# Local softmax attention with negated scores, squares and sums split by kind, and the rotation of q moved behind the clip

## The chip, the cores and the metric

The kernel runs on one core of a Trainium2 chip, as one program. The metric is the device time of one execution in microseconds. Times of instructions come from the hardware profiler's trace of one execution.

## The reference, cut to what matters

The whole is an AdaLN block over 4096 tokens of 256 features: a layer norm with modulation, a ratio attention of 16 heads, a residual, a second norm, and then a feed-forward part of two layers on two sequences of 2048. Each of these layers holds a local softmax attention and a gated MLP. The change lies in the local attention, which is:

```python
h = shift_token(x)
q, k, v = split(h @ wqkv)                      # 8 heads of 64 columns each
q, k = l2norm(q) * q_scale, l2norm(k) * k_scale
q = q * cos * scale + rotate_half(q) * sin * scale
k = k * cos / scale + rotate_half(k) * sin / scale
sim = einsum(q * 8, [k of the window before, k of this window])   # windows of 128 tokens
sim = where(mask, -max_float, sim)
out = softmax(sim) @ [v before, v]
x = x + out @ wo
```

l2norm divides a head's 64 columns by the larger of their norm and 1e-12.

## The kernel before

The kernel has six stages: constants, the projection of the ratio attention, the ratio attention, its closing with the second norm, the two layers (`window_attention`, then `gated_mlp`, in a hardware loop of two rounds), and a last one that transposes and stores. Between stages all engines meet.

`window_attention` handles 4096 tokens as 32 blocks of 128 tokens, which lie on the 128 partitions. Every engine has its own program, written out by hand: a function `turn(x, before, ahead)` that is called block by block, in which x is the block whose scores are made, `before` the block in front of it and `ahead` the one after it. Work on the three is interleaved. Four turns make one round of a hardware loop; first and last blocks are written out. Engines meet only through semaphores, and each engine takes its instructions in the order of its turn.

In one turn TensorE (PE) does, in this order: scores(x, 0) and scores(x, 1) (L1037; 0 and 1 are two groups of four heads), between them project(ahead, 0) and project(ahead, 1) (L1016: q and k of the next block), turn_probs(before, 1) (L1048, transposes of the probabilities), values(before, 0) (L1061), project(ahead, 2) (v), turn_probs(x, 0), values(before, 1), turn_qk(ahead) (L1027, transposes of normalized q and k), output(before) (L1073). turn_qk waits for `normed` (L1213 on VectorE) and for `p_kept` (keep_probs(x, 0), L1149 on ScalarE), since both kinds of transposes use the same PSUM tile, ps_t.

VectorE (DVE) does mask_scores(x, 0) (L1223), invert(before, 1) (L1236, a reciprocal of four sums), maximum(x, 0) (L1228, and its sign change L1230), tables(ahead, 0) (L1192 and L1193: q by the cosine and by the sine table), mask_scores(x, 1), invert(x, 0), tables(ahead, 1), rotate_q(ahead) (L1198, L1199), sums(ahead) (L1204, and the clip L1206), normalize(ahead) (L1213), maximum(x, 1), keep_k(ahead) (L1218), keep_f1(before) (L1240).

ScalarE (ACT) does softmax(x, 0) (L1142, four Exp with their sums), keep_probs(before, 1), square(ahead) (L1120), norms(ahead) (L1125 and L1128: logarithm and exponential that make 1/norm), keep_v(ahead) (L1132), keep_probs(x, 0), keep_out(before) (L1155), keep_q(ahead) (L1136), softmax(x, 1).

GpSimd (POOL) does probs(before, 1) (L980: exponentials times the reciprocal), stage and scale for block x + 2 (L958, L959, L967), probs(x, 0), rotate_k(ahead) (L974, L975). Two small table loads a block come through SyncE's queue.

The order in VectorE's turn that the change touches:

```python
mask_scores(x, 0, mask)
if before:
    invert(before, 1)
maximum(x, 0)
...
    tables(ahead, 1)
    rotate_q(ahead)
    sums(ahead)
    normalize(ahead)
maximum(x, 1)
```

Of the kernel before, what the change touches and what calls it, by code (L numbers as in the profile page):

```python
# [5 lines left out]
ALU = mybir.AluOpType  # L6
# [6 lines left out]
P = 128  # L13
# [43 lines left out]
ONE = 1  # L57
# [3 lines left out]
CLOSE = ("w_loaded o_loaded0 o_loaded1 pair_a pair_b o_ready y_done gate_done x_ready x_kept mean_done cen_ready "  # L61
    "sq_ready var_done ln_done rstd_ready norm_done out_ready zeroed").split()
WINDOW = ("w_loaded masks_loaded tab0 tab1 cleared staged0 staged1 scaled0 scaled1 projected squared sums clipped lnd "
    "rinv v_kept sind rot_q rot_k normed qk_turned q_kept k_kept scored masked mx_done maxed exped "
    "recip probs p_turned p_kept valued o_kept outp f1_ready").split()
MLP = ("w_loaded staged0 staged1 mean_done cen_ready sq_ready var_done ln_done rstd_ready norm_done h_ready "
    "g_done a_done gelu_done hidden out_done f0_ready").split()
# [802 lines left out]
def window_attention(nc, a, c, s, weights, layer, f0, f1):  # L870


    with ExitStack() as t:
# [4 lines left out]
            return t.enter_context(nc.psum_tensor("wa_" + name, shape, F32))  # L878

        KINDS, HALF = 2, FD // 2  # L880
        QW = KINDS * INNER
        PAIRS = INNER // P
        HG = FH // 2
        w, wo, qk_scale = weights.qkv, weights.out, weights.qk_scale
# [3 lines left out]
        sn = sb("sn", [P, 2, KINDS, FD])  # L888
        masks = sb("masks", [P, 3, 2 * P])
        hst = sb("hst", [P, 2, DH, P])  # L890
        sq = sb("sqs", [P, QW])
        ss = sb("ss", [P, 2 * FH])
        lns = sb("lns", [P, 2 * FH])
        rn = sb("rn", [P, 2 * FH])
# [4 lines left out]
        kT = sb("kT", [P, PAIRS, 2, P])  # L899
        vv = sb("vv", [P, VRING, INNER])  # L900
        sm = sb("sm", [P, 2, HG, 2 * P])
        mx = sb("mx", [P, 2, HG])
        nmx = sb("nmx", [P, 2, HG])
        pr = sb("pr", [P, 2, HG, 2 * P])
        den = sb("den", [P, 2, HG])
        rden = sb("rden", [P, 2, HG])
# [97 lines left out]
        def _(pe):  # L1004
            def project(x, n):

                if n == 0:
                    pe.wait_ge(s[f"staged{x.par}"], x.half * 2 + 2 + ONE)

                    pe.wait_ge(s["squared"], x.b + ONE)  # L1010
                    if not (isinstance(x.b, int) and x.b < 2):
                        pe.wait_ge(s["f1_ready"], x.b - 2 + ONE)
                elif n == 2:
                    pe.wait_ge(s["v_kept"], x.b + ONE)
                for k in range(DH):
                    mm = nc.tensor.matmul(ps_p[:, n, :], hst[:, x.par, k, :], w[:, k, n * INNER:(n + 1) * INNER],  # L1016
                                          start=(k == 0), stop=(k == DH - 1))
                mm.then_inc(s["projected"], 1)
# [47 lines left out]
            def output(x, ahead):  # L1066

                pe.wait_ge(s["o_kept"], x.b + 1 + ONE)
                if ahead:
                    pe.wait_ge(s["squared"], ahead.b + 1 + ONE)  # L1070
                for m in range(DH):
                    for y in range(PAIRS):
                        mm = nc.tensor.matmul(ps_p[:, 0, m * P:(m + 1) * P], wo[:, y, m * P:(m + 1) * P], oT[:, y, :],  # L1073
                                              start=(y == 0), stop=(y == PAIRS - 1))
                mm.then_inc(s["outp"], 1)
# [37 lines left out]

        @block.scalar
        def _(act):
            def square(x):

                act.wait_ge(s["sind"], x.b * KINDS + KINDS + ONE)
                act.wait_ge(s["sums"], x.b + ONE)
                nc.scalar.activation(sq[:], ps_p[:, 0:KINDS, :], ACT.Square).then_inc(s["squared"], 1)  # L1120

            def norms(x):

                act.wait_ge(s["clipped"], x.b + 1 + ONE)
                nc.scalar.activation(lns[:], ss[:], ACT.Ln).then_inc(s["lnd"], 1)  # L1125
                act.wait_ge(s["lnd"], x.b + 1 + ONE)
                act.wait_ge(s["normed"], x.b + ONE)
                nc.scalar.activation(rn[:], lns[:], ACT.Exp, scale=-0.5).then_inc(s["rinv"], 1)  # L1128

            def keep_v(x):  # L1130
                act.wait_ge(s["projected"], x.b * 3 + 3 + ONE)
                nc.scalar.activation(vv[:, x.slot, :], ps_p[:, KINDS, :], ACT.Copy).then_inc(s["v_kept"], 1)  # L1132

            def keep_q(x):
                act.wait_ge(s["qk_turned"], x.b + 1 + ONE)
                nc.scalar.activation(qT[:], ps_t[:, 0, :].rearrange("p (x n) -> p x n", x=PAIRS), ACT.Copy).then_inc(s["q_kept"], 1)  # L1136

            def softmax(x, g):

                act.wait_ge(s["maxed"], x.b * 2 + (g + 1) + ONE)  # L1140
                for hh in range(HG):
                    nc.scalar.activation(pr[:, g, hh, :], sm[:, g, hh, :], ACT.Exp, bias=nmx[:, g, hh:hh + 1],  # L1142
                                         accum_out=den[:, g, hh:hh + 1]).then_inc(s["exped"], 1)

            def keep_probs(x, g):
                act.wait_ge(s["p_turned"], x.b * 2 + (g + 1) + ONE)
                if g == 0 and not (isinstance(x.b, int) and x.b == 0):
                    act.wait_ge(s["valued"], x.b * 2 - 1 + ONE)
                nc.scalar.activation(pT[:, g].rearrange("p h s n -> p (h s n)"), ps_t[:].rearrange("p a n -> p (a n)"), ACT.Copy)\  # L1149
                  .then_inc(s["p_kept"], 1)  # L1150

            def keep_out(x):
                act.wait_ge(s["valued"], x.b * 2 + 2 + ONE)
                act.wait_ge(s["outp"], x.b + ONE)
                nc.scalar.activation(oT[:], ps_o[:], ACT.Copy).then_inc(s["o_kept"], 1)  # L1155

            def turn(x, before, ahead):
                softmax(x, 0)
                if before:
                    keep_probs(before, 1)  # L1160
                if ahead:
                    square(ahead)
                    norms(ahead)
                    keep_v(ahead)
                keep_probs(x, 0)
                if before:
                    keep_out(before)
                if ahead:
                    keep_q(ahead)
                softmax(x, 1)  # L1170

            act.preload_act_table_set("natural_log_exp_and_others")
            act.wait_ge(s["cleared"], 3 + ONE)
            square(At(0, 0))
            norms(At(0, 0))
            keep_v(At(0, 0))
            keep_q(At(0, 0))
            blocks(act, turn)
            last = At(0, NB - 1)
            keep_probs(last, 1)  # L1180
            keep_out(last)

        @block.vector
        def _(dve):
# [13 lines left out]
                nc.vector.tensor_tensor(u[:, 0, :, 0:HALF], u[:, 0, :, 0:HALF], v[:, 0, :, HALF:FD], ALU.subtract).then_inc(s["rot_q"], 1)  # L1198
                nc.vector.tensor_tensor(u[:, 0, :, HALF:FD], u[:, 0, :, HALF:FD], v[:, 0, :, 0:HALF], ALU.add).then_inc(s["rot_q"], 1)  # L1199

            def sums(x):
                dve.wait_ge(s["squared"], x.b + 1 + ONE)
                dve.wait_ge(s["lnd"], x.b + ONE)
                nc.vector.tensor_reduce(ss[:], sq[:].rearrange("p (h d) -> p h d", d=FD), AX_X, ALU.add).then_inc(s["sums"], 1)  # L1204
                dve.wait_ge(s["sums"], x.b + 1 + ONE)
                nc.vector.tensor_scalar(ss[:], ss[:], 1e-24, None, ALU.max).then_inc(s["clipped"], 1)  # L1206

            def normalize(x):
# [14 lines left out]
                nc.vector.tensor_tensor(sm[:, g].rearrange("p (r x) n -> p r x n", r=2), ps_s[:].rearrange("p r (x n) -> p r x n", x=2),  # L1223
                                        bcast(bcast(mask, 1, 2), 1, 2), ALU.add).then_inc(s["masked"], 1)

            def maximum(x, g):
                dve.wait_ge(s["masked"], x.b * 2 + (g + 1) + ONE)
                nc.vector.tensor_reduce(mx[:, g, :], sm[:, g], AX_X, ALU.max).then_inc(s["mx_done"], 1)  # L1228
                dve.wait_ge(s["mx_done"], x.b * 2 + (g + 1) + ONE)
                nc.vector.tensor_scalar(nmx[:, g, :], mx[:, g, :], -1.0, None, ALU.mult).then_inc(s["maxed"], 1)  # L1230

            def invert(x, g):
                dve.wait_ge(s["exped"], x.b * FH + HG * (g + 1) + ONE)
# [9 lines left out]
            def turn(x, before, ahead):  # L1243
                mask = masks[:, 0 if before is None else (1 if x.par == 0 else 2), :]
                mask_scores(x, 0, mask)
                if before:
                    invert(before, 1)
                maximum(x, 0)
                if ahead:
                    tables(ahead, 0)  # L1250
                mask_scores(x, 1, mask)
                invert(x, 0)
                if ahead:
                    tables(ahead, 1)
                    rotate_q(ahead)
                    sums(ahead)
                    normalize(ahead)
                maximum(x, 1)
                if ahead:
                    keep_k(ahead)  # L1260
                if before:
                    keep_f1(before)

            dve.wait_ge(s["masks_loaded"], 16 + ONE)
            dve.wait_ge(s["cleared"], 3 + ONE)
            tables(At(0, 0), 0)
            tables(At(0, 0), 1)
            rotate_q(At(0, 0))
            sums(At(0, 0))
            normalize(At(0, 0))  # L1270
            keep_k(At(0, 0))
            blocks(dve, turn)
            invert(At(0, NB - 1), 1)
            keep_f1(At(0, NB - 1))
    rearm(nc, s)

# [265 lines left out]
def constants():  # L1542
# [21 lines left out]
    co, si = np.cos(ang).astype(f32), np.sin(ang).astype(f32)  # L1564
    qk_scale = f32(8)
    for name, x in (("k_xcos", co), ("k_xsin", si)):
        tab = np.stack([x * scale * qk_scale, x / scale], axis=1)
        pad = np.zeros((P, 2, FD // 2), f32)
        k[name] = np.concatenate([tab, pad]).reshape(NB + 1, P, 2, FD // 2)
    i, j = np.arange(P)[:, None], np.arange(P)[None, :]  # L1570
    low = f32(-np.finfo(f32).max)
    cur = np.where(i < j, low, f32(0))
    before = np.where(i > j, low, f32(0))
    none = np.full((P, P), low, f32)

    k["k_masks"] = np.ascontiguousarray(np.stack([np.concatenate(x, axis=1) for x in ((cur, none), (cur, before), (before, cur))], axis=1))
    return k
# [22 lines left out]
```

## Time and profile before

| | us |
|---|---|
| runs, median of 3 | 5107.51 |
| runs, lowest and highest | 5105.07 and 5108.35 |
| profiled execution, its own time | 5109.34 |
| profiled execution, its span | 5107.6 |
| PE busy in the span | 4715.7 (92%) |
| DVE busy | 3905.5 (76%) |
| ACT busy | 3483.3 (68%) |
| POOL busy | 3221.3 (63%) |

The span runs from the first instruction to the last. Shares over the whole span mix stages with different limits; most of it is the ratio attention. The local attention of the two layers lies at about 3413 to 3956 and 4245 to 4795 us of the span. An engine's name with a line stands for all instructions that this line issues. Matmuls are pipelined and their ends are modelled, so neighbouring rows of an engine overlap by a little.

### The profile page before, as it was taken

The numbers are of one execution on the slowest core, as the hardware profiler recorded it, in microseconds if no ns is written. First come the engines' busy times: TensorE is split into PE (matmuls) and PEld (weight loads), VectorE is DVE, ScalarE is ACT, GpSimd is POOL, SyncE is SP. The second block draws the span as 40 slices with busy tenths as digits, with TensorE's granted clock in tenths as the row PEclk, the third lists the DMA queues.
The fourth block names the chain that finished last, engine by engine and source line by source line (L and its number), as shares of the span: only waits on it lengthen the run. The fifth ranks groups of instructions, "written<-read, shape, count | busy, mean of one in ns | idle before, by whom it ended". The sixth has DMA issues, their size and how long they took to land. (4 is left out here: it accounts for less than half of the span.)

```text
span 5107.6 us, 98482 instructions
## 1 busy us (share of the span) xinstructions
PE 4715.7 (92%) x24776; PEld 1896.1 (37%) x24776; DVE 3905.5 (76%) x5858; ACT 3483.3 (68%) x4555; POOL 3221.3 (63%) x2014
## 2 busy tenths in 40 slices
PE   6759999999999999999999999769998998999798
PEld 3313333333333333333333333226565344665444
DVE  4758888888888888888888888758887225888422
ACT  3558888888888888888888888525555223555322
POOL 2358898998898898888988988614443002444200
PEclk9879999999999999999999999989999998999899
DMA  3440220121022022022112200230000000000000
GB/s 108 136 93 5 31 30 14 22 31 27 9 31 30 6 30 31 5 31 30 16 20 30 30 6 6 72 105 5 4 4 2 17 0 25 4 4 4 18 0 33
DMA packets 104435, 140.97 MB, mean 28 GB/s; under 512 B 41324, under 2 KB 77760, under 8 KB 98240
## 3 DMA queue, kind: packets, MB, share of 16 engines
q1 hardware_dynamic: 104384, 140.34, 13.4%
q8 instruction: 26, 0.43, 0.0%
q14 instruction: 25, 0.20, 0.0%
HBM read 94.13 MB, written 46.14 MB: 27 GB/s over the span
## 5 line engine op out<-in xcount | busy, mean ns | idle before, releaser
L526 POOL TENSOR_TENSOR y<-y 128x1024 f32<-128x1024 f32 x1408 | 2641.8, 1895 | 322.2 <-ACT y L617 318.0
L655 DVE TENSOR_TENSOR wt<-ps_n,y 128x512 f32<-128x512 f32 x4096 | 2565.4, 684 | 363.8 <-PE ps_n L567 361.2
L617 ACT ACTIVATE y<-ps_d 128x1024 f32<-128x1024 f32 x2048 | 1990.7, 1021 | 374.0 <-DVE wt L655 216.6
L567 PE MATMUL ps_n<-qr,kr 96*128 x4096 | 1408.4, 382 | 15.3 <-DVE wt L655 12.9
L544 PE MATMUL ps_d<-qf,kf 96*128 (+1 forms) x4104 | 1224.6, 380 | 0.3 <-ACT y L617 0.3
L551 PE MATMUL ps_o<-wt,v_pair 128*32 128x512 f32 x8200 | 1092.9, 605 | 0.8 <-DVE wt L655 0.8
L567 PEld LDWEIGHTS ps_n<-qr,kr 96*128 x4096 | 335.6, 97 | 1187.2 <-issue 936.4
L626 ACT ACTIVATE y<-y 128x1024 f32<-128x1024 f32 x640 | 677.4, 1058 | 8.1
L980 POOL TENSOR_TENSOR wa_pr<-wa_pr,wa_rden 128x1024 f32<-128x1024 f32 x128 | 242.4, 1894 | 623.1 <-DVE wa_rden L1236 623.1
L544 PEld LDWEIGHTS ps_d<-qf,kf 96*128 (+1 forms) x4104 | 399.2, 97 | 458.9 <-issue 13.4
L1142 ACT ACTIVATE wa_pr<-wa_sm,wa_nmx 128x256 f32<-128x256 f32 x512 | 253.0, 496 | 236.6 <-DVE wa_nmx L1230 236.6
L1016 PE MATMUL wa_ps_p<-w_qkv_l,wa_hst 128*128 128x512 f32 x768 | 388.1, 630 | 14.0 <-issue 8.1
L1448 DVE SCALAR_TENSOR_TENSOR mlp_hm<-mlp_ps_a,b,mlp_ge 128x512 f32<-128x512 f32 x96 | 72.0, 749 | 339.0 <-PE mlp_ps_a L1351 331.9
L1413 ACT ACTIVATE mlp_ge<-mlp_ps_g,b 128x512 f32<-128x512 f32 x96 | 65.9, 687 | 386.2 <-PE mlp_ps_g L1351 386.2
L551 PEld LDWEIGHTS ps_o<-wt,v_pair 128*32 128x32 f32 x8200 | 161.3, 108 | 413.6 <-DVE wt L655 246.7
L1315 POOL COPY mlp_hs<-f 128x512 f32 x16 | 9.8, 616 | 323.2 <-DVE mlp_cen L1429 299.1
L1016 PEld LDWEIGHTS wa_ps_p<-w_qkv_l,wa_hst 128*128 128x128 f32 x768 | 133.7, 193 | 167.3 <-issue 167.3
L1351 PE MATMUL mlp_ps_g<-mlp_hn,w 128*128 128x512 f32 (+1 forms) x384 | 186.0, 607 | 7.5 <-DVE mlp_hn L1439 7.5
L1223 DVE TENSOR_TENSOR wa_sm<-wa_ps_sc,wa_masks 128x1024 f32<-128x1024 f32 x128 | 155.8, 1217 | 40.5 <-PE wa_ps_sc L1037 40.4
L1361 PE MATMUL mlp_ps_out<-mlp_hm,w 128*128 128x512 f32 (+1 forms) x384 | 182.6, 600 | 0.0
L1351 PE MATMUL mlp_ps_a<-mlp_hn,w 128*128 128x512 f32 (+1 forms) x384 | 181.7, 595 | 0.0
L1027 PE MATMUL wa_ps_t<-ident,wa_qkn 128*128 128x128 f32 x512 | 72.2, 286 | 107.6 <-DVE wa_qkn L1213 107.6
(142 smaller groups left out, 4009.0 us busy)
## 6 DMA issues: line engine op xcount, KB each, us to landing
qk_part<-p SPq DMA_DIRECT2D x24, 1024.0 KB, 4.5
value_groups<-osb SPq DMA_DIRECT2D x512, 32.0 KB, 1.6
og<-value_groups SPq DMA_DIRECT2D x32, 512.0 KB, 7.5
qf<-qk_part SPq DMA_DIRECT2D x96, 128.0 KB, 4.5
kf<-qk_part SPq DMA_DIRECT2D x96, 128.0 KB, 7.7
qr<-qk_part SPq DMA_DIRECT2D x96, 128.0 KB, 11.0
kr<-qk_part SPq DMA_DIRECT2D x96, 128.0 KB, 14.2
w_qkv_l<-in_L_ffn_wqkv SPq DMA_DIRECT2D x3, 1536.0 KB, 6.6
```

The lines of the kernel that those rows point to most:

```text
L526: nc.gpsimd.tensor_tensor(y[:, r], y[:, r], y[:, r], ALU.mult).then_inc(sq_pool, 1)
L544: mm = nc.tensor.matmul(ps_d[:, u % 2, j, :], kf[:, ds(k_at + (2 * u + j) * P, P)], qf[:, ds(q_at, CH)], start=True, stop=True)
L551: mm = nc.tensor.matmul(ps_o[32 * g:32 * g + 32, :], v_pair[:, tile, :], wt[:, tile % WRING, :], start=(quad == 0), stop=(quad == QUADS - 1))
L567: nc.tensor.matmul(ps_n[:, tile % NRING, :], kr[:, ds(k_at + tile * P, P)], qr[:, ds(q_at, CH)], start=True, stop=True).then_inc(num_done, 1)
L617: nc.scalar.activation(y[:, u % YRING], ps_d[:, u % 2], ACT.Abs_reciprocal_sqrt).then_inc(rsqrt_done, 1)
L626: nc.scalar.activation(y[:, q % YRING], y[:, q % YRING], ACT.Square).then_inc(sq_act, 1)
L655: nc.vector.tensor_tensor(wt[:, tile % WRING, :], ps_n[:, tile % NRING, :], y[:, u % YRING, tile % 2, :], ALU.mult).then_inc(w_ready, 1)
L980: nc.gpsimd.tensor_tensor(pr[:, g], pr[:, g], bcast(rden[:, g, :], 2, 2 * P), ALU.mult).then_inc(s["probs"], 1)
L1016: mm = nc.tensor.matmul(ps_p[:, n, :], hst[:, x.par, k, :], w[:, k, n * INNER:(n + 1) * INNER], start=(k == 0), stop=(k == DH - 1))
L1142: nc.scalar.activation(pr[:, g, hh, :], sm[:, g, hh, :], ACT.Exp, bias=nmx[:, g, hh:hh + 1], accum_out=den[:, g, hh:hh + 1]).then_inc(s["e ...
L1351: return nc.tensor.matmul((ps_g if n else ps_a)[at:at + size, x % 2, :], w1[:, k, n * HID + lo:n * HID + lo + size], hn[:, par, k, :], sta ...
L1361: mm = nc.tensor.matmul(ps_o[:, m, :], w2[0:size, x, m * P:(m + 1) * P], hm[0:size, x % 2, :], start=(x == 0), stop=(x == NHT - 1))
```

## The change

Scores come out negated: the constant table by which q is multiplied has the opposite sign, and the mask adds the largest float where it added the lowest. The row maximum and its sign change become one row minimum, which goes straight to Exp as its bias, with a scale of -1. The square of q and k and the sums over heads are done for q and for k separately; ScalarE squares q's half ahead of keep_probs(before, 1) and k's half behind it. The clip is a function of its own. VectorE's rotation of q comes behind the clip and no longer ahead of the sums. The reciprocal of group 1 moves from the next block's turn to the end of its own. TensorE's and GpSimd's programs keep their order; the counts for which TensorE waits on `squared` are doubled.

```diff
-                    pe.wait_ge(s["squared"], x.b + ONE)
+                    pe.wait_ge(s["squared"], x.b * KINDS + ONE)
...
-            def square(x):
+            def square(x, n):
-                act.wait_ge(s["sind"], x.b * KINDS + KINDS + ONE)
-                act.wait_ge(s["sums"], x.b + ONE)
-                nc.scalar.activation(sq[:], ps_p[:, 0:KINDS, :], ACT.Square).then_inc(s["squared"], 1)
+                act.wait_ge(s["sind"], x.b * KINDS + (n + 1) + ONE)
+                act.wait_ge(s["sums"], x.b * KINDS + ONE)
+                nc.scalar.activation(sq[:, n, :], ps_p[:, n, :], ACT.Square).then_inc(s["squared"], 1)
...
-                act.wait_ge(s["maxed"], x.b * 2 + (g + 1) + ONE)
+                act.wait_ge(s["mn_done"], x.b * 2 + (g + 1) + ONE)
                 for hh in range(HG):
-                    nc.scalar.activation(pr[:, g, hh, :], sm[:, g, hh, :], ACT.Exp, bias=nmx[:, g, hh:hh + 1],
+                    nc.scalar.activation(pr[:, g, hh, :], sm[:, g, hh, :], ACT.Exp, bias=mn[:, g, hh:hh + 1], scale=-1.0,
...
                 softmax(x, 0)
+                if ahead:
+                    square(ahead, 0)
                 if before:
                     keep_probs(before, 1)
                 if ahead:
-                    square(ahead)
+                    square(ahead, 1)
                     norms(ahead)
...
-            def sums(x):
-                dve.wait_ge(s["squared"], x.b + 1 + ONE)
+            def sums(x, n):
+                dve.wait_ge(s["squared"], x.b * KINDS + (n + 1) + ONE)
                 dve.wait_ge(s["lnd"], x.b + ONE)
-                nc.vector.tensor_reduce(ss[:], sq[:].rearrange("p (h d) -> p h d", d=FD), AX_X, ALU.add).then_inc(s["sums"], 1)
-                dve.wait_ge(s["sums"], x.b + 1 + ONE)
+                nc.vector.tensor_reduce(ss[:, n * FH:(n + 1) * FH], sq[:, n].rearrange("p (h d) -> p h d", d=FD), AX_X, ALU.add)\
+                  .then_inc(s["sums"], 1)
+
+            def clip(x):
+                dve.wait_ge(s["sums"], x.b * KINDS + KINDS + ONE)
                 nc.vector.tensor_scalar(ss[:], ss[:], 1e-24, None, ALU.max).then_inc(s["clipped"], 1)
...
-            def maximum(x, g):
+            def minimum(x, g):
                 dve.wait_ge(s["masked"], x.b * 2 + (g + 1) + ONE)
-                nc.vector.tensor_reduce(mx[:, g, :], sm[:, g], AX_X, ALU.max).then_inc(s["mx_done"], 1)
-                dve.wait_ge(s["mx_done"], x.b * 2 + (g + 1) + ONE)
-                nc.vector.tensor_scalar(nmx[:, g, :], mx[:, g, :], -1.0, None, ALU.mult).then_inc(s["maxed"], 1)
+                nc.vector.tensor_reduce(mn[:, g, :], sm[:, g], AX_X, ALU.min).then_inc(s["mn_done"], 1)
...
                 mask_scores(x, 0, mask)
-                if before:
-                    invert(before, 1)
-                maximum(x, 0)
+                minimum(x, 0)
                 if ahead:
                     tables(ahead, 0)
                 mask_scores(x, 1, mask)
                 invert(x, 0)
                 if ahead:
                     tables(ahead, 1)
+                    sums(ahead, 0)
+                    sums(ahead, 1)
+                    clip(ahead)
                     rotate_q(ahead)
-                    sums(ahead)
                     normalize(ahead)
-                maximum(x, 1)
+                minimum(x, 1)
                 if ahead:
                     keep_k(ahead)
                 if before:
                     keep_f1(before)
+                invert(x, 1)
...
-        tab = np.stack([x * scale * qk_scale, x / scale], axis=1)
+        tab = np.stack([-x * scale * qk_scale, x / scale], axis=1)
...
-    low = f32(-np.finfo(f32).max)
+    high = f32(np.finfo(f32).max)
```

## Rows read from the trace of the kernel before

**Rows 1.** Stretch; busy us (instructions) of PE, PEld, DVE, ACT, POOL; granted clock; DMA.

```profile
3447.00:3933.00 486.00, 439.77 (x2998) 293.57 (x2998) 408.91 (x570) 269.49 (x719) 203.59 (x236) 1.00 0.02 4
```

**Rows 2.** Waits, same stretch of 30 blocks: total us, times, longest.

```profile
PEld wa_ps_t L1027 <- ACT wa_pT L1149: 49.8, 28, 1.8
PE wa_ps_t L1027 <- DVE wa_qkn L1213: 46.2, 30, 1.6
```

**Rows 3.** Timeline, one block, PE: start, duration, instruction, [idle before <- releaser].

```profile
3721.84 1.13 PE L1037 MATMUL wa_ps_sc<-wa_kT,wa_qT 64*128 64x256 f32 x8
...
3725.89 1.98 PE L1016 MATMUL wa_ps_p<-w_qkv_l,wa_hst 128*128 128x512 f32 x4
...
3729.75 1.98 PE L1016 MATMUL wa_ps_p<-w_qkv_l,wa_hst 128*128 128x512 f32 x4
3731.57 1.04 PE L1048 MATMUL wa_ps_t<-ident,wa_pr 128*128 128x128 f32 x8
3732.53 1.15 PE L1061 MATMUL wa_ps_ov<-wa_pT,wa_vv 128*64 128x128 f32 x16
3735.25 1.09 PE L1027 MATMUL wa_ps_t<-ident,wa_qkn 128*128 128x128 f32 x8 [1.57 <-DVE wa_qkn L1213]
...
3738.05 0.49 PE L1037 MATMUL wa_ps_sc<-wa_kT,wa_qT 64*128 64x256 f32 x2
```

**Rows 4.** Timeline of the same block, DVE.

```profile
3723.03 1.23 DVE L1223 TENSOR_TENSOR wa_sm<-wa_ps_sc,wa_masks 128x1024 f32<-128x1024 f32 x1 [0.51 <-PE wa_ps_sc L1037]
...
3724.28 1.22 DVE L1228 TENSOR_REDUCE wa_mx<-wa_sm 128x4 f32<-128x1024 f32 x1
3725.54 0.79 DVE L1230 TENSOR_SCALAR wa_nmx<-wa_mx 128x4 f32<-128x4 f32 x1
...
3729.24 0.68 DVE L1193 TENSOR_TENSOR wa_vs<-wa_ps_p,wa_sn 128x512 f32<-128x512 f32 x1
3729.95 1.04 DVE L1198 TENSOR_TENSOR wa_u<-wa_u,wa_vs 128x256 f32<-128x256 f32 x1
3730.92 0.94 DVE L1199 TENSOR_TENSOR wa_u<-wa_u,wa_vs 128x256 f32<-128x256 f32 x1
3731.78 1.21 DVE L1204 TENSOR_REDUCE wa_ss<-wa_sqs 128x16 f32<-128x1024 f32 x1
3733.02 0.17 DVE L1206 TENSOR_SCALAR wa_ss<-wa_ss 128x16 f32<-128x16 f32 x1
3733.89 1.23 DVE L1213 TENSOR_TENSOR wa_qkn<-wa_u,wa_rn 128x1024 f32<-128x1024 f32 x1 [0.70 <-ACT wa_rn L1128]
```

**Rows 5.** Timeline of the same block, ACT.

```profile
3722.53 0.19 ACT L1142 ACTIVATION_READ_ACCUMULATOR wa_pr<-wa_sm,wa_nmx 128x1 f32 x1
3726.37 0.51 ACT L1142 ACTIVATE wa_pr<-wa_sm,wa_nmx 128x256 f32<-128x256 f32 x1 [3.65 <-DVE wa_nmx L1230]
...
3733.47 0.21 ACT L1128 ACTIVATE wa_rn<-wa_lns 128x16 f32<-128x16 f32 x1
3733.60 0.58 ACT L1132 ACTIVATE wa_vv<-wa_ps_p 128x512 f32<-128x512 f32 x1
3734.07 1.02 ACT L1149 ACTIVATE wa_pT<-wa_ps_t 128x1024 f32<-128x1024 f32 x1
```

**Rows 6.** Timeline of the same block, POOL.

```profile
3724.41 1.89 POOL L980 TENSOR_TENSOR wa_pr<-wa_pr,wa_rden 128x1024 f32<-128x1024 f32 x1 [8.18 <-DVE wa_rden L1236]
...
3728.82 1.89 POOL L980 TENSOR_TENSOR wa_pr<-wa_pr,wa_rden 128x1024 f32<-128x1024 f32 x1 [1.20 <-DVE wa_rden L1236]
```

**Rows 7.** Timeline, start of the first layer, the first rotation: DVE and POOL.

```profile
3421.22 0.43 DVE L1198 TENSOR_TENSOR wa_u<-wa_u,wa_vs 128x256 f32<-128x256 f32 x1
3421.26 0.96 POOL L974 TENSOR_TENSOR wa_u<-wa_u,wa_vs 128x256 f32<-128x256 f32 x1 [3.20 <-DVE wa_vs L1193]
...
3422.43 1.21 DVE L1204 TENSOR_REDUCE wa_ss<-wa_sqs 128x16 f32<-128x1024 f32 x1
```

**Rows 8.** Timeline, last block of the first layer, DVE.

```profile
3936.22 0.79 DVE L1230 TENSOR_SCALAR wa_nmx<-wa_mx 128x4 f32<-128x4 f32 x1
```

More of the change, by code:

```diff
@@ L63 @@
 WINDOW = ("w_loaded masks_loaded tab0 tab1 cleared staged0 staged1 scaled0 scaled1 projected squared sums clipped lnd "
-    "rinv v_kept sind rot_q rot_k normed qk_turned q_kept k_kept scored masked mx_done maxed exped "
+    "rinv v_kept sind rot_q rot_k normed qk_turned q_kept k_kept scored masked mn_done exped "
     "recip probs p_turned p_kept valued o_kept outp f1_ready").split()
@@ L880, in window_attention @@
         KINDS, HALF = 2, FD // 2
-        QW = KINDS * INNER
         PAIRS = INNER // P
@@ L890, in window_attention @@
         hst = sb("hst", [P, 2, DH, P])
-        sq = sb("sqs", [P, QW])
+        sq = sb("sqs", [P, KINDS, INNER])
         ss = sb("ss", [P, 2 * FH])
@@ L901, in window_attention @@
         sm = sb("sm", [P, 2, HG, 2 * P])
-        mx = sb("mx", [P, 2, HG])
-        nmx = sb("nmx", [P, 2, HG])
+        mn = sb("mn", [P, 2, HG])
         pr = sb("pr", [P, 2, HG, 2 * P])
@@ L1069, in output @@
                 if ahead:
-                    pe.wait_ge(s["squared"], ahead.b + 1 + ONE)
+                    pe.wait_ge(s["squared"], ahead.b * KINDS + KINDS + ONE)
                 for m in range(DH):
@@ L1173, in _ @@
             act.wait_ge(s["cleared"], 3 + ONE)
-            square(At(0, 0))
+            for n in range(KINDS):
+                square(At(0, 0), n)
             norms(At(0, 0))
@@ L1267, in _ @@
             tables(At(0, 0), 1)
+            sums(At(0, 0), 0)
+            sums(At(0, 0), 1)
+            clip(At(0, 0))
             rotate_q(At(0, 0))
-            sums(At(0, 0))
             normalize(At(0, 0))
@@ L1272, in _ @@
             blocks(dve, turn)
-            invert(At(0, NB - 1), 1)
             keep_f1(At(0, NB - 1))
@@ L1570, in constants @@
     i, j = np.arange(P)[:, None], np.arange(P)[None, :]
-    low = f32(-np.finfo(f32).max)
-    cur = np.where(i < j, low, f32(0))
-    before = np.where(i > j, low, f32(0))
-    none = np.full((P, P), low, f32)
+    high = f32(np.finfo(f32).max)
+    cur = np.where(i < j, high, f32(0))
+    before = np.where(i > j, high, f32(0))
+    none = np.full((P, P), high, f32)
     k["k_masks"] = np.ascontiguousarray(np.stack([np.concatenate(x, axis=1) for x in ((cur, none), (cur, before), (before, cur))], axis=1))
```

## The prediction

> **What bounds the kernel now.** I read the page first (share of each engine, slices), then the engine busy time by stretch, to find where the change lives. The changed function runs once in each of two layers, some 540 us each. Over the steady part of a layer TensorE is busy 439.77 of 486.00 us and VectorE 408.91, at a granted clock of 1.00 [rows 1]. No engine is full, so the waits decide.
>
> The waits of that stretch name one on TensorE: turn_qk (L1027) waits for the normalized q and k, 46.2 us in 30 blocks, 1.54 us a block [rows 2]. The weight loads of the same line are put down to ScalarE's copy of the probabilities (L1149) instead: two releasers end that wait nearly together, which is what this prediction turns on.
>
> Then the timeline of one block, engine by engine. I count from the start of its scores at 3721.84 and call that t. The next block's scores start at t 16.21 (3738.05), and that is the period. TensorE works in its written order without a gap up to values(before, 1), which starts at 10.69 and ends at 11.84 [rows 3]; then it stands until 13.41, runs turn_qk, output and the next scores. The distance from turn_qk to the next scores is 2.80 and stays so: nothing but TensorE's own work lies in it.
>
> What is late at 13.41? VectorE's chain: mask at 1.19, maximum 2.44, sign change 3.70 to 4.49, the last table product to 8.08, rotation of q 8.11 to 10.02, sums 9.94 to 11.15, clip to 11.35, normalize 12.05 to 13.28 [rows 4]. And ScalarE's: logarithm and exponential end at 11.84 (they need the clip), then keep_v, then keep_probs(x, 0) from 12.23 to 13.25, which empties the PSUM tile that turn_qk writes [rows 5]. Both come within 0.03 us of each other, and both hang on the clip.
>
> **The change part by part.**
>
> *The sign change goes.* Scores come out negated, the row's minimum goes to Exp as its bias. Two instructions L1230 a block leave. The second costs 0.17; the first 0.79, because GpSimd's probs (2.57 to 4.46) runs beside it: it ends 0.03 after that one [rows 4, 6]. The minimum replaces the maximum at the same shape. No row shows a minimum; the nearest is the maximum itself, 1.21, as lower end; as upper end I allow it twice that. I take 1.21, since the two differ in the comparison alone. invert(before, 1) also leaves the place between mask and minimum, but the minimum still has to wait for the end of the mask (2.42), so it starts at 2.45 as before, ends at 3.66, and softmax(x, 0) starts at 3.70 instead of 4.53. Exp with a scale of -1 is the same instruction; L1128 already has a scale.
>
> *invert(x, 1) moves to the end of VectorE's turn.* Queued behind it is the next block's mask. Its input, the last Exp of softmax(x, 1), ends at 0.88 of the next block [rows 5]; so the reciprocal runs 0.91 to 1.08, and the mask waits for the scores until 1.19 anyway. Cost nothing; its cover is that 0.1 us. GpSimd's probs(before, 1) starts at 1.1 instead of 2.57 and stops colliding.
>
> *Tables.* VectorE goes on at 3.58 (the reduce less the 0.08 by which neighbours overlap): two table products to 4.78, mask(x, 1) to 5.99. invert(x, 0) can start at 5.92; its Exp, 2.07 us after 3.70, ends at 5.77. The second tables need project(ahead, 1), whose end is TensorE's own 6.03 [rows 3], so they run 6.08 to 7.36 instead of 6.82 to 8.08. From here the gain is 0.72.
>
> *Squares and sums by kind.* ScalarE squares q's half behind softmax(x, 0), 5.7 to 6.3, then keep_probs(before, 1), which TensorE still releases at 6.94 and which ends at 7.96, then k's half. A half square is priced by keep_v, 128x512 from PSUM: 0.58 against 1.02 for 1024 columns [rows 5]. It runs 7.85 to 8.43. A half reduce is priced by the table product: 128x512 takes 0.68 where 128x1024 takes 1.23 [rows 4], so 0.67. sums(q) 7.28 to 7.95, beside the square of k; sums(k) 8.50 to 9.17; clip 9.20 to 9.37, instead of 11.35. The splits cost 0.13 more on VectorE and 0.14 on ScalarE, both in time that was idle. The Trainium skill (Perfetto Trace Analysis, Optimizing Scalar/DVE Operations) advises larger operations on a saturated engine and gives about 0.06 us of overhead for each VectorE operation from SBUF; by it the split would cost half of what the rows say, on an engine that this trace shows with 2.5 us idle a block.
>
> *Rotation of q behind the clip, that of k alone.* Before, the two rotations ran at once: VectorE's two instructions took 1.04 and 0.94, and the first also sat through the end of probs (8.87) [rows 4, 6]. At the stage's start, with GpSimd idle, the same VectorE instruction took 0.43, and GpSimd's, begun at its side, ended 0.57 after it [rows 7]. So rotate_k, behind probs(x, 0) (6.15 to 8.04 at its 1.89), now takes two such 0.57 and runs 8.0 to about 9.15, beside reduces, and rotate_q 9.29 to 10.06, beside nothing and under the logarithm and exponential of ScalarE, which end 0.49 after the clip as before (9.86). normalize runs 10.10 to 11.33, 1.95 earlier than before. The skill (SBUF — State Buffer, Who interferes with whom) says that a VectorE instruction with two SBUF inputs and a GpSimd one that reads SBUF exclude each other for a whole instruction; the 0.43 and 1.04 agree.
>
> *What ends last then.* keep_v follows at 9.93 (project(ahead, 2) ends at 9.89 [rows 3]) and is through by 10.5. keep_probs(x, 0) needs turn_probs(x, 0), which TensorE ends at 10.77: 10.80 to 11.82. So turn_qk is released by that copy and no longer by normalize (11.33). From release to start the rows give 0.13 (normalize) and 0.16 (the copy) behind two late waits [rows 3 to 5]; the shortest handover between two engines in them is 0.04 (sign change to Exp). I take 0.11: turn_qk at 11.93, against 13.41. **1.48 us a block**; the ends of the unknown are 1.57, the whole idle time, and 1.43. TensorE then has some 0.1 idle left: the period is 14.73 against its 14.64 busy.
>
> *Ends of a layer.* At the start and in block 0 the rotation leaves the path: 1.21 from L1198's to L1204's start [rows 7], less 0.13, 1.08 each. In the last block the sign change (0.79 [rows 8]) goes, with its handover: 0.83. Together 3.0 a layer.
>
> **Sum.** 60 x 1.48 + 2 x 3.0 = 94.8 us. The profiled execution took 5109.34; that gives 5014.5. The median of the runs is 5107.51, 1.83 less: **5013**.
>
> **The rivals.**
> A. VectorE's chain still ends last. It has 0.4 us of room (11.33 + 0.13 against 11.93). The clip is a small tensor_scalar like the sign change, which waited out a running GpSimd instruction; if rotate_k is late by a few tenths the clip waits for its end, and with it normalize and keep_v. Late squares, or a minimum at twice 1.21, do the same. A clip 1.0 us late puts turn_qk at some 12.5: 0.9 a block, 60 x 0.9 + 6 = 60, **5048**. Against it: rotate_k is worked out to end 0.05 before the clip, and 0.4 of slip costs nothing. The skill's rule above (SBUF — State Buffer) makes this wait a whole GpSimd instruction, some 0.6 us, if they meet.
> B. Slower: invert(x, 1) holds the next mask. VectorE takes its instructions in order, so where softmax(x, 1) ends later than the scores, the mask, and with it everything down to normalize, waits. It decides from 2.1 us of lateness on (0.1 cover, 0.5 room, 1.48 gain); at 2.6 us it costs 60 x 0.5 = 30, **5137**. Against it: ScalarE starts that softmax behind keep_q, which follows turn_qk, and its end stays 0.25 us ahead of the scores' by the rows (0.88 against 1.13) [rows 3, 5].
> C. No change: TensorE's 1.5 us of idle time only moves, in front of the next scores, because keep_k stands behind the minimum. **5107**. Against it: the minimum would end at 12.5, keep_k at 13.8, and the scores are due at 14.73.
>
> **How the numbers follow.** Forecast 0.75; A 0.18; B 0.04; C 0.03. The forecast's own range is 5003 (all of the 1.57, and some 5 us more at the layers' ends, which I know least) to 5025. The range reaches over A: 5001 to 5058. Within 0.2% (10 us, what a measurement of this kernel can tell from no change) only C falls. Faster 0.93, same 0.03, slower 0.04.
>
> **What would show it.** In the profile after: scores at a pitch of 14.7; turn_qk waiting about 0.1 us and for ScalarE's copy; rotate_q's instructions at 0.43 and GpSimd's at about 0.6; no line like L1230; the clip at 0.17 just behind the end of rotate_k; the reciprocal of group 1 ahead of the mask, without a wait of the mask for it. It is wrong if the clip or rotate_q shows a long duration beside GpSimd, if turn_qk still waits for VectorE, or if the mask starts later than 0.06 after the scores.

## The result and the profile after

The changed kernel takes 5019.63 us (median of 4 runs, 5016.71 to 5020.72) against 5107.93 before on the same chip: ratio 0.9824, 95% interval 0.9807 to 0.9841, 88 us faster. The forecast was 5013. The profiled execution after took 5016.71, 92.6 less than the profiled one of before; the sum had said 94.8.

First the steady stretch of the first layer: the engine busy time. Columns as in [rows 1].

```profile
3447.00:3890.00 443.00, 439.05 (x2998) 293.31 (x2996) 360.04 (x539) 276.84 (x751) 192.15 (x236) 1.00 0.02 4
```

TensorE does the work of [rows 1] in 443 us in place of 486, and is idle for 4 of them in place of 46. The waits of that stretch have no row for TensorE's matmuls any more; the row of [rows 2], 46.2 us for the normalized q and k, is gone. What is left of turn_qk's waiting for VectorE is a row of its weight loads, in 8 of the 30 blocks:

```profile
PEld wa_ps_t L1025 <- DVE wa_qkn L1217: 2.8, 8, 0.4
```

Then one block of the changed kernel, TensorE: start, duration, instruction.

```profile
3698.43 1.13 PE L1035 MATMUL wa_ps_sc<-wa_kT,wa_qT 64*128 64x256 f32 x8
...
3709.12 1.14 PE L1059 MATMUL wa_ps_ov<-wa_pT,wa_vv 128*64 128x128 f32 x16
3710.40 1.06 PE L1025 MATMUL wa_ps_t<-ident,wa_qkn 128*128 128x128 f32 x8
...
3713.18 1.13 PE L1035 MATMUL wa_ps_sc<-wa_kT,wa_qT 64*128 64x256 f32 x8
```

The scores start 14.75 apart (3698.43 and 3713.18), where [rows 3] have 16.21. turn_qk, now L1025, starts at t 11.97, counted from this block's scores, in place of 13.41; the forecast was 11.93. VectorE in the same block:

```profile
3699.43 0.18 DVE L1238 RECIPROCAL wa_rden<-wa_den 128x4 f32<-128x4 f32 x1 [0.33 <-ACT wa_pr L1140]
3699.61 1.22 DVE L1227 TENSOR_TENSOR wa_sm<-wa_ps_sc,wa_masks 128x1024 f32<-128x1024 f32 x1
3700.87 1.22 DVE L1232 TENSOR_REDUCE wa_mn<-wa_sm 128x4 f32<-128x1024 f32 x1
...
3705.70 0.68 DVE L1205 TENSOR_REDUCE wa_ss<-wa_sqs 128x8 f32<-128x512 f32 x1
3706.91 0.69 DVE L1205 TENSOR_REDUCE wa_ss<-wa_sqs 128x8 f32<-128x512 f32 x1 [0.54 <-ACT wa_sqs L1118]
3707.63 0.23 DVE L1210 TENSOR_SCALAR wa_ss<-wa_ss 128x16 f32<-128x16 f32 x1
3707.78 0.41 DVE L1199 TENSOR_TENSOR wa_u<-wa_u,wa_vs 128x256 f32<-128x256 f32 x1
...
3708.72 1.23 DVE L1217 TENSOR_TENSOR wa_qkn<-wa_u,wa_rn 128x1024 f32<-128x1024 f32 x1 [0.19 <-DVE wa_u L1200]
```

Against [rows 4]: the reduce is followed by no sign change; the sums take 0.68 and 0.69, the clip starts at t 9.20 as worked out, the rotation costs 0.41 an instruction in place of 1.04 and 0.94, and normalize ends at t 11.52, 0.45 before turn_qk starts. ScalarE, and GpSimd's two rotations, answer to [rows 5, 6]:

```profile
3706.29 0.59 ACT L1118 ACTIVATE wa_sqs<-wa_ps_p 128x512 f32<-128x512 f32 x1
...
3708.15 0.22 ACT L1126 ACTIVATE wa_rn<-wa_lns 128x16 f32<-128x16 f32 x1
3708.35 0.60 ACT L1130 ACTIVATE wa_vv<-wa_ps_p 128x512 f32<-128x512 f32 x1
3709.23 1.02 ACT L1147 ACTIVATE wa_pT<-wa_ps_t 128x1024 f32<-128x1024 f32 x1 [0.28 <-PE wa_ps_t L1046]
```

```profile
3706.43 0.72 POOL L972 TENSOR_TENSOR wa_u<-wa_u,wa_vs 128x256 f32<-128x256 f32 x1
3707.11 0.72 POOL L973 TENSOR_TENSOR wa_u<-wa_u,wa_vs 128x256 f32<-128x256 f32 x1
```

keep_probs(x, 0), L1147, now waits for TensorE's own transposes (its row says so), ends at 3710.25, and turn_qk starts 0.15 later. That is the wait that is left: the next operation starts 1.07 behind values(before, 0) in this block and 1.08 in the one before it, where TensorE waits for nothing, so after values(before, 1), at 3709.12, it could have gone on at 3710.20.

One thing differs in one block of four. In the first block of a round of the hardware loop the mask starts 0.34 late, and the clip is long; VectorE and GpSimd in such a block:

```profile
3684.68 0.18 DVE L1238 RECIPROCAL wa_rden<-wa_den 128x4 f32<-128x4 f32 x1 [0.33 <-ACT wa_pr L1140]
3685.20 1.23 DVE L1227 TENSOR_TENSOR wa_sm<-wa_ps_sc,wa_masks 128x1024 f32<-128x1024 f32 x1 [0.35 <-PE wa_ps_sc L1035]
...
3692.88 0.58 DVE L1210 TENSOR_SCALAR wa_ss<-wa_ss 128x16 f32<-128x16 f32 x1
```

```profile
3692.71 0.72 POOL L973 TENSOR_TENSOR wa_u<-wa_u,wa_vs 128x256 f32<-128x256 f32 x1
```

From the reciprocal's start to the mask's lie 0.52 us, 0.18 elsewhere. The clip then ends at 3693.46, 0.03 after GpSimd's rotation. Yet the next scores are again 14.75 apart (3683.68 and 3698.43): the time that VectorE has to spare takes it, and all of it, since normalize ends there at 3695.55, 0.05 behind ScalarE's copy (3695.50). Six of the eight waits of weight loads above fall into such blocks.

### The profile page after: what moved, and what is told of

It reads as the page before. It is cut to its first block and busy times, and to the rows that moved or that the text cites. A ratio compares the mean times of both kernels' runs of the same rounds, so it can differ in the third digit from the quotient of the medians.

```text
span 5014.9 us, 98619 instructions
## 1 busy us (share of the span) xinstructions
PE 4710.9 (94%) x24776; PEld 1892.7 (38%) x24776; DVE 3804.1 (76%) x5794; ACT 3497.4 (70%) x4619; POOL 3197.6 (64%) x2014
## 5 line engine op out<-in xcount | busy, mean ns | idle before, releaser
L1140 ACT ACTIVATE wa_pr<-wa_sm,wa_mn 128x256 f32<-128x256 f32 x512 | 253.2, 497 | 188.8 <-DVE wa_mn L1232 188.8
L1147 ACT ACTIVATE wa_pT<-wa_ps_t 128x1024 f32<-128x1024 f32 x128 | 131.1, 1024 | 64.2 <-PE wa_ps_t L1046 64.2
```

## The experiments

Pitch is the distance of the scores of neighbouring blocks in the first layer; where it alternates, the mean of four blocks. The medians of the eight kernels of the first two groups stand against 5106.99 and 5106.02 of before.

| kernel | median us | ratio to before, interval | pitch |
|---|---|---|---|
| before | 5107.93 | | 16.21 |
| changed | 5019.63 | 0.9824 (0.9807 to 0.9841) | 14.75 |
| negated scores alone | 5059.02 | 0.9901 (0.9884 to 0.9917) | 15.39 |
| split and rotation alone | 5042.43 | 0.9865 (0.9849 to 0.9882) | 15.12 |
| changed, reciprocal back | 5020.31 | 0.9823 (0.9807 to 0.9840) | 14.75 |
| changed, whole squares | 5052.90 | 0.9890 (0.9873 to 0.9906) | 15.23 |
| changed, rotation ahead | 5068.45 | 0.9922 (0.9906 to 0.9939) | 15.51 |
| changed, no rotation of q | 5017.21 | 0.9824 (0.9808 to 0.9840) | 14.75 |
| changed, clip five times | 5052.83 | 0.9893 (0.9877 to 0.9910) | 15.30 |
| changed, v around turn_probs | 5006.08 | 0.9802 (0.9786 to 0.9818) | 14.62 |

Diffs are cut. The first stands against the kernel before, the others against the changed kernel.

**Negated scores alone.** With it go the signs of table and mask and the scale of Exp, as in the change.

```diff
-                nc.vector.tensor_reduce(mx[:, g, :], sm[:, g], AX_X, ALU.max).then_inc(s["mx_done"], 1)
-                dve.wait_ge(s["mx_done"], x.b * 2 + (g + 1) + ONE)
-                nc.vector.tensor_scalar(nmx[:, g, :], mx[:, g, :], -1.0, None, ALU.mult).then_inc(s["maxed"], 1)
+                nc.vector.tensor_reduce(mn[:, g, :], sm[:, g], AX_X, ALU.min).then_inc(s["mn_done"], 1)
```

> The kernel before with the negated scores alone: minimum in place of maximum, no sign change; squares, sums, rotation and reciprocal stay. Theory (one chain, ended by the clip): softmax(x, 0) and the tables move up by 0.72 to 0.83, but rotate_q then meets more of probs(x, 0) and gives some of it back, so the clip comes 0.55 to 0.75 earlier: pitch of the scores 15.5 to 15.7 (16.21 before), 35 to 48 us faster than before, about 5060 to 5073. Rival (removed VectorE time counts in full): 0.96 a block, about 5046.

48 us faster than before, 0.82 a block. The time lies at the edge of the theory's band; the pitch, 15.39, lies outside its 15.5 to 15.7. What failed is that the rotation would give some of the gain back to GpSimd: its two instructions take 0.94 each, no more than in [rows 4], and the clip comes 0.83 earlier (t 10.35 in place of 11.18). VectorE's rotation of q and the wait that stays on TensorE, from the timeline and the waits of this kernel:

```profile
3607.79 0.94 DVE L1197 TENSOR_TENSOR wa_u<-wa_u,wa_vs 128x256 f32<-128x256 f32 x1
3608.66 0.94 DVE L1198 TENSOR_TENSOR wa_u<-wa_u,wa_vs 128x256 f32<-128x256 f32 x1
```

```profile
PE wa_ps_t L1026 <- DVE wa_qkn L1212: 20.7, 28, 0.8
```

turn_qk waits 0.74 a block for normalize in place of 1.54. The rival, removed VectorE time in full, would have been 5046.

**Split and rotation alone.** The changed kernel with the maximum, the sign change and the reciprocal's place of the kernel before.

> The kernel before with the squares and sums by kind and the rotation of q behind the clip, but maximum, sign change and the reciprocal in their old places. Theory: the tables end at 8.08 as before, the clip comes at 9.4 to 9.6 or, if it waits out both instructions of rotate_k, at 10.3; turn_qk at 11.9 to 12.5: pitch 14.75 to 15.3, 55 to 90 us faster than before, so together with the negated scores alone more than the whole change gave. Rival (the gains of the parts add up to that of the whole, 88 us): what the negated scores alone leave, 40 to 53 us.

65 us faster than before. Alone, the two parts give 48 and 65 us, 113 together; the whole change gives 88. The clip took 0.17 here, but the first instruction of rotate_q then met rotate_k (0.98 against 0.41 of its second), and a wait for normalize was left:

```profile
3609.66 0.17 DVE L1211 TENSOR_SCALAR wa_ss<-wa_ss 128x16 f32<-128x16 f32 x1
3609.75 0.98 DVE L1200 TENSOR_TENSOR wa_u<-wa_u,wa_vs 128x256 f32<-128x256 f32 x1
3610.65 0.41 DVE L1201 TENSOR_TENSOR wa_u<-wa_u,wa_vs 128x256 f32<-128x256 f32 x1
```

```profile
PE wa_ps_t L1026 <- DVE wa_qkn L1218: 12.9, 27, 0.5
```

**Reciprocal back between mask and minimum.**

```diff
                 mask_scores(x, 0, mask)
+                if before:
+                    invert(before, 1)
                 minimum(x, 0)
...
-                invert(x, 1)
```

> The changed kernel with the reciprocal of group 1 back between mask and minimum. Theory: it was covered in both places, pitch stays 14.75, within 3 us of the changed kernel. Rival (at the end of the turn it holds the next mask): pitch 14.6, 6 to 12 us faster than the changed kernel; other rival (probs(before, 1), started later, meets more of VectorE's work): slower by 5 us or more.

The same within 1 us. But in this kernel no mask is late and no clip is long: its longest clip takes 0.24, where the changed kernel's takes 0.61. So the reciprocal's new place does cause the late mask, and it costs nothing as long as there is room.

**Whole squares and sums**, the rotation of q still behind the clip.

```diff
                 softmax(x, 0)
-                if ahead:
-                    square(ahead, 0)
                 if before:
                     keep_probs(before, 1)
                 if ahead:
-                    square(ahead, 1)
+                    square(ahead)
...
-                    sums(ahead, 0)
-                    sums(ahead, 1)
+                    sums(ahead)
```

> The changed kernel with square and sums whole again (one square behind keep_probs(before, 1), one reduce), rotation of q still behind the clip. Theory: square 7.9 to 8.9, sum to 10.15, clip to 10.35, then norms, keep_v and keep_probs(x, 0) to 12.4: turn_qk at 12.5, pitch 15.3 to 15.4, 33 to 40 us slower than the changed kernel. Rival (TensorE sets the pace with room to spare): pitch stays 14.75, within 5 us.

33 us slower than the changed kernel, with a pitch of 15.23, just under the theory's. TensorE waits again:

```profile
PE wa_ps_t L1025 <- DVE wa_qkn L1213: 16.5, 28, 0.6
```

**Rotation of q ahead of the sums**, squares still split.

```diff
+                    rotate_q(ahead)
                     sums(ahead, 0)
                     sums(ahead, 1)
                     clip(ahead)
-                    rotate_q(ahead)
```

> The changed kernel with the rotation of q ahead of the sums again; squares and sums stay split. Theory: the rotation runs beside probs(x, 0) and rotate_k and costs 1.6 to 1.9 in place of 0.7 hidden ones, clip at 10.8 instead of 9.4; turn_qk at 12.9: pitch 15.6 to 15.8, 50 to 63 us slower than the changed kernel. Rival (the order does not matter, the split of the square gave the gain): pitch under 15.0, under 15 us slower.

49 us slower than the changed kernel: of the parts taken back one at a time, this costs most. It is just short of the theory's band. The rotation takes 0.94 an instruction and puts the sums off by 1.72, as expected, but it runs in part while VectorE would wait for the square of k (the 0.54 of the block above), so the clip comes 1.21 later (t 10.41) and not 1.4. What turn_qk waits for is now put down to ScalarE's copy, which hangs on the same clip:

```profile
PE wa_ps_t L1025 <- ACT wa_pT L1147: 23.7, 27, 1.2
```

**No rotation of q.** The two instructions are left out; q goes on unrotated.

> The changed kernel without the rotation of q (two VectorE instructions a block left out, q stays unrotated). Theory: the rotation hides under norms and VectorE's chain has 0.3 of room, so nothing moves: pitch 14.75, within 3 us of the changed kernel. Rival (VectorE's chain still sets the end): 0.3 to 0.7 a block, 18 to 42 us faster.

Ratio 0.9824, as the changed kernel; pitch 14.75. Without the rotation normalize waits for ScalarE's exponential, so not all of the 0.75 that the rotation takes comes off VectorE's chain. In a block whose scores start at 3694.11 normalize starts at t 9.96 in place of 10.29:

```profile
3704.07 1.23 DVE L1217 TENSOR_TENSOR wa_qkn<-wa_u,wa_rn 128x1024 f32<-128x1024 f32 x1 [0.53 <-ACT wa_rn L1126]
```

An end of that chain 0.33 earlier brings nothing.

**The clip five times.**

```diff
+                for m in range(4):
+                    nc.vector.tensor_scalar(ss[:], ss[:], 1e-24, None, ALU.max).then_inc(s["reclip"], 1)
+                    dve.wait_ge(s["reclip"], x.b * 4 + m + 1 + ONE)
```

> The changed kernel with the clip done five times in place of once (the same result), some 0.2 each with its wait, 0.8 us more ahead of norms and normalize. Theory: 0.2 to 0.35 of it is covered, then keep_probs(x, 0) and normalize come late: pitch 15.15 to 15.35, 25 to 36 us slower than the changed kernel. Rival (TensorE sets the pace with more room): under 10 us. Rival (no room at all): 48 us or more.

33 us slower: 0.55 a block in the mean (15.22 in most blocks, some 15.56 in the first of a round), so of the 0.9 that the four add, about 0.35 was covered. The waits show normalize as the releaser again:

```profile
PE wa_ps_t L1025 <- DVE wa_qkn L1220: 18.3, 28, 0.9
```

**project(ahead, 2) around turn_probs(x, 0).** A try at the wait that is left. On TensorE one half of v's projection goes ahead of the transposes and one behind, so that these come 0.9 earlier; ScalarE copies them before it copies v.

```diff
-                if ahead:
-                    project(ahead, 2)
+                if ahead:
+                    project_v(ahead, 0)
                 turn_probs(x, 0)
+                if ahead:
+                    project_v(ahead, 1)
...
                     norms(ahead)
-                    keep_v(ahead)
                 keep_probs(x, 0)
+                if ahead:
+                    keep_v(ahead)
```

> The changed kernel with project(ahead, 2) halved around turn_probs(x, 0) on TensorE, and on ScalarE keep_probs(x, 0) ahead of keep_v. Theory: turn_qk's last wait is for that copy, about 0.2 us a block; with turn_probs(x, 0) 0.9 earlier the copy ends before TensorE comes to turn_qk: pitch 14.55 to 14.62, 8 to 12 us faster than the changed kernel. Rival (the wait passes to normalize, or TensorE's 0.2 is its own change of operation): pitch 14.7 to 14.75, within 3 us.

Faster than the changed kernel, 11 us by the ratios: pitch 14.58 in three blocks and 14.73 in the fourth. Both edits, TensorE's and ScalarE's, go together here; which of them is needed stays open. TensorE's busy time in one stretch of 430 us, the changed kernel and this one (columns as in [rows 1]):

```profile
3450.00:3880.00 430.00, 426.18 (x2912) 284.52 (x2911) 350.16 (x525) 268.78 (x728) 186.91 (x232) 1.00 0.02 4
```

```profile
3450.00:3880.00 430.00, 429.46 (x2941) 284.34 (x2940) 353.87 (x534) 269.15 (x737) 189.21 (x231) 1.00 0.02 4
```

To compare them on one chip, the changed kernel, this one, and the changed one with the clip done twice ran side by side.

> The changed kernel once more, beside the two that follow on the same chip: pitch 14.75 and 85 to 92 us faster than before, by every theory; it is there to compare with.

> project(ahead, 2) halved around turn_probs(x, 0), and keep_probs(x, 0) ahead of keep_v, once more beside the changed kernel. Theory: turn_qk's last 0.2 us of waiting is gone but for a loop's first block, pitch 14.62 in the mean against 14.75: 8 to 15 us faster than the changed kernel on the same chip. Rival (the earlier difference was that of two chips): within 3 us.

> The changed kernel with the clip done twice (the same result), 0.2 us more ahead of norms and normalize. Theory: VectorE's chain has 0.3 us of room, so this is covered: pitch 14.75, within 4 us of the changed kernel. Rival (every delay of the clip counts): 12 us slower.

The medians were 5020.00 (5017.77 to 5024.40), 5006.28 (5002.66 to 5014.49) and 5020.37 (5016.87 to 5024.82), before 5113.29; the ratios 0.9823 (0.9810 to 0.9836), 0.9799 (0.9785 to 0.9813) and 0.9820 (0.9807 to 0.9834). The second clip is covered in three blocks of four; in the first of a round 0.15 of it shows (pitch 14.90, 14.79 in the mean). v around turn_probs is 14 us faster by the medians, with no run above one of the changed kernel, though the two intervals overlap. Its pitch accounts for 8 (60 x 0.13). Another 5 lie at the starts and ends of the layers (the two layers together took 996.1 and 983.0 in the profiles), which also differ between executions of one kernel (below), so only the 8 are shown to be the edit's.

**The same with the reciprocal back**, to see whether the 14.73 comes from the late mask.

> project(ahead, 2) halved around turn_probs(x, 0), keep_probs(x, 0) ahead of keep_v, and the reciprocal of group 1 back between mask and minimum. With project(ahead, 2) halved alone the pitch is 14.58 in three blocks and 14.73 in the fourth, which is the one whose mask comes 0.35 late and whose clip takes 0.59. Theory (VectorE's loop branch behind the reciprocal makes that mask late, and the late clip then meets rotate_k): pitch 14.58 in every block, clip 0.24 at most, some 2 us faster than with project(ahead, 2) halved alone, about 5004. Rival (the loop itself costs TensorE 0.15 a round): 14.73 stays.

5003.50 (5002.30 to 5008.88), ratio 0.9794 (0.9780 to 0.9807), before 5109.85; pitch 14.58 throughout, longest clip 0.25, and TensorE without a gap in the stretch:

```profile
3450.00:3880.00 430.00, 430.00 (x2953) 284.87 (x2954) 348.95 (x534) 269.60 (x732) 189.31 (x231) 1.00 0.02 4
```

It has the lowest median of all kernels here, some 15 us under the changed one by the ratios. That the reciprocal's place is worth something here is shown by the pitch (60 x 0.04, 2.4 us) and not by the times, whose intervals overlap.

## Why the prediction came out so

*What bounds it.* Right: one wait on TensorE, 1.54 a block. With the whole change it is gone, and an earlier end of VectorE's chain (no rotation of q) moves nothing.

*Gain per block.* 1.48 forecast, 1.46 measured. The step that was off is the handover from ScalarE's copy to turn_qk, taken as 0.11: it is 0.15 (3710.25 to 3710.40), as the copy's row of before had it (0.16). Of these 0.04 the way from turn_qk to the next scores gave 0.02 back (2.78 in place of 2.80).

*The releaser changes.* Right: keep_probs(x, 0) ends last, no longer normalize; with project(ahead, 2) halved around the transposes and that copy ahead of keep_v the wait went away. This cap, and TensorE's own 14.58 behind it, is why 48 and 65 us do not add up to 113: alone the parts gave 0.82 and 1.09 a block, together 1.91, and TensorE had no more than 16.21 - 14.58 = 1.63 to give.

*Room on VectorE.* Room is the time by which normalize may be late at no cost. Put at 0.4 in the text, it is 0.3: normalize ends at t 11.52 in place of 11.33. Its start was taken as the end of the rotation plus 0.04, and the trace has 0.19 there; I had kept that gap for ScalarE's exponential alone. One more clip is covered in most blocks, four more are not.

*rotate_k.* Two times 0.57 forecast, two times 0.72 measured. The prologue's 0.57 was read as what is left after VectorE's instruction ends; the GpSimd instruction does part of its work before that. So the clip does meet rotate_k's end: 0.23 in most blocks, 0.58 in one of four. That long clip is a sign by which the prediction was to be wrong, and it occurs: rival A's mechanism is there and stays within the room. The Trainium skill (SBUF — State Buffer, Who interferes with whom) counts tensor_scalar, which the clip is, among the VectorE operations that can take the ports shared with GpSimd, and says that whichever of the two engines issues first holds them for its whole instruction. The long clip, which ended 0.03 after GpSimd's instruction, agrees.

*The reciprocal at the end of the turn.* "Cost nothing; its cover is that 0.1 us" failed. In a usual block the reciprocal starts at t 1.00, not 0.91, and the mask directly at its end, 1.18: the cover is used up. In one block of four the loop wraps round between the two, reciprocal to mask takes 0.52 in place of 0.18, and the mask is late, another of the signs. It is rival B's effect by another way: the reciprocal, which B has late, starts at t 1.00 there too, and 0.34 us is far from the 2.1 from which B would decide. With the reciprocal back it is gone.

*The sign change and the split.* As worked out: softmax(x, 0) starts at t 3.69 (3.70), the clip at 9.20 (9.20), a half reduce takes 0.68 (0.67), the minimum 1.22, as the maximum.

*Starts and ends of the layers.* 3.0 a layer was a sum over rows at one clock. From the first projection to VectorE's last addition the first layer took 541.4 before and 496.6 after, which leaves 1.0 beyond 30 x 1.46; the second 546.8 and 496.7, which leaves 6.3. In the last block values(last) took, in the two layers before and then in the two after:

```profile
3949.93 2.33 PE L1061 MATMUL wa_ps_ov<-wa_pT,wa_vv 128*64 128x128 f32 x32
4787.87 3.26 PE L1061 MATMUL wa_ps_ov<-wa_pT,wa_vv 128*64 128x128 f32 x32
```

```profile
3906.74 3.65 PE L1059 MATMUL wa_ps_ov<-wa_pT,wa_vv 128*64 128x128 f32 x32
4695.13 3.65 PE L1059 MATMUL wa_ps_ov<-wa_pT,wa_vv 128*64 128x128 f32 x32
```

The granted clock in these four stretches was 1.00, 0.60, 0.53 and 0.53, so TensorE ran at the higher of its two levels (2.4 GHz) in the first and mostly at the lower (1.2 GHz) in the last two. It had stood 2.66 or 2.67 us shortly before in all four; the rows do not show why the clocks differ. Earlier instructions of the second layer's last block were slower before, too (output 3.71 in place of 2.05). So the sum of the ends, 7.3 against 6.0, is near the forecast by luck: neither layer has the 3.0.

*The time.* In the two profiles the layers gave 95.0; the stages ahead of them took 3.0 more in the one after, those between and behind 0.7 less, with nothing changed in any of them. That makes the 92.7 between the spans, near the sum's 94.8. The medians differ by 88.3 only, and 5019.63 lies 6.6 above the forecast. The pitch explains 1.2 of it (60 x 0.02). The rest is not traced to a step; it is as large as the difference between layers of one kernel (541.4 and 546.8 before; 499.5 and 496.6 in another profile of the changed kernel).

## What to carry to other kernels

Where two releasers end one wait within a few hundredths of a microsecond, work out both after the change: the one that the edit moves less caps the gain, and parts that each bring much alone do not add up. Place a VectorE instruction of a few columns by GpSimd's timeline and not by its size: here a clip of 0.17 took 0.58, and a sign change of 0.17 took 0.79, each until 0.03 after the GpSimd instruction beside it. An instruction moved to the end of a loop's body can stand in front of the loop's wrap, which took 0.34 us here; a cover of 0.1 us isn't enough there.

## What the runs showed that I had not expected

The wrap of the hardware loop costs VectorE 0.34 us (reciprocal to mask 0.52 in place of 0.18) when work stands ready on both sides of it; before, keep_f1 stood last and the mask waited 0.51 for the scores [rows 4], and the wrap fell into that wait. The trace shows nothing in the gap, so what takes the time in it, the branch or something that comes with it, stays open. GpSimd's rotation of 128x256 takes 0.72 with VectorE in reduces, and 0.91 beside VectorE's rotation, while VectorE's takes 0.41 and 0.94: each of the two loses time to the other.
